# Graph kernel on one core: the zero stores of the query rows move from ScalarE's queue to SyncE's, and the store of a batch's sums is issued one column later

**Trace summary.** The page is one execution under the profiler, slowest core; times in us unless marked ns, Lnnn a source line. Parts: engine busy times, 40 slices in busy tenths (PEclk is TensorE's granted clock), DMA queues, the critical chain, the costliest instruction groups (busy, mean ns, idle before and its releaser), DMA issues. The chain is left out here.

```text
span 5743.9 us, 46208 instructions
## 1 busy us (share of the span) xinstructions
PE 3715.3 (65%) x13468; PEld 2446.7 (43%) x13468; DVE 4526.4 (79%) x7904; ACT 1444.1 (25%) x4020; POOL 3507.9 (61%) x3626
## 2 busy tenths in 40 slices
PE   2777777986666626999997444444444444444899
PEld 1655666873444415666665111112111111112666
DVE  8787888989366626888865899999999999997434
ACT  1333333333333323323321111111111111111422
POOL 3777777777777775433312777777777777775100
PEclk9855555555555557999998677777777777777999
DMA  3544444444433332211113888888888888886200
GB/s 87 159 152 153 149 150 159 145 151 150 150 108 101 111 114 63 68 62 63 60 42 120 260 284 277 287 280 279 287 278 280 284 278 284 282 278 199 66 20 26
DMA packets 328279, 968.57 MB, mean 169 GB/s; under 512 B 84476, under 2 KB 124101, under 8 KB 315994
## 3 DMA queue, kind: packets, MB, share of 16 engines
q0 software_dynamic: 198672, 578.35, 32.8%
q1 hardware_dynamic: 80970, 211.35, 10.4%
q10 hardware_dynamic: 48384, 175.92, 7.9%
HBM read 670.63 MB, written 294.73 MB: 168 GB/s over the span
## 5 line engine op out<-in xcount | busy, mean ns | idle before, releaser
L1803 POOL DMA_INDIRECT big<-keys_values,idx x1674 | 1587.4, 948 | 509.9 <-issue 508.4
L596 POOL DMA_INDIRECT big<-in_edge_attr,big x1568 | 1521.6, 970 | 610.1 <-issue 459.4
L2032 PE MATMUL bank<-big,ident 128*128 128x512 f32 x1674 | 949.0, 732 | 1159.7 <-DVE big L1883 1124.2
L909 PE MATMUL bank<-big,ident 128*128 128x128 f32 x2976 | 1124.9, 481 | 525.4 <-ACT bank L957 507.1
L2032 PEld LDWEIGHTS bank<-big,ident 128*128 128x128 f32 x1674 | 388.2, 239 | 1720.0 <-DVE big L1883 1228.7
L909 PEld LDWEIGHTS bank<-big,ident 128*128 128x128 f32 x2976 | 737.5, 307 | 835.1 <-ACT bank L957 719.6
L957 ACT ACTIVATE bank<-bank,big 128x128 f32<-128x128 f32 x1485 | 508.0, 342 | 1259.9 <-PE bank L909 1255.2
L1905 DVE TENSOR_TENSOR big<-big,bank 128x1536 f32<-128x1536 f32 x279 | 479.5, 1746 | 120.4 <-DMA big<-keys_values,idx 120.4
L648 DVE TENSOR_TENSOR big<-big,bank 128x1024 bf16<-128x1024 bf16 x400 | 484.4, 1211 | 97.6 <-PE bank L855 97.1
L1910 DVE TENSOR_REDUCE big<-big 128x48 f32<-128x1536 f32 x279 | 486.2, 1743 | 0.0
L1915 DVE TENSOR_TENSOR big<-big,bank 128x1536 f32<-128x1536 f32 x279 | 476.9, 1736 | 0.0
(11 more groups left out here) (357 smaller groups left out, 4571.8 us busy)
## 6 DMA issues: line engine op xcount, KB each, us to landing
running_sums<-big ACTq DMA_DIRECT2D x196, 512.0 KB, 2.9
running_attention<-big SPq DMA_DIRECT2D x46, 1632.0 KB, 7.5
queries_by_row<-big ACTq DMA_DIRECT2D x139, 512.0 KB
big<-queries_by_row SPq DMA_DIRECT2D x46, 1536.0 KB, 8.7
big<-keys_values,idx POOLq DMA_INDIRECT x1674, 3.8
big<-in_edge_attr,big POOLq DMA_INDIRECT x1568
keys_values<-big SPq DMA_DIRECT2D x5, 1792.0 KB, 6.8
big<-x_after_layer SPq DMA_DIRECT2D x7, 896.0 KB, 5.5
```

The lines of the kernel that those rows point to most:

```text
L596: pool.indirect_dma_start(out=z.rows[:, r, k, :], out_offset=None, in_=w["edge_attr_128"][:, :], in_offset=bass.IndirectOffsetOnAxis(ap=z. ...
L909: pe.matmul(sum_of(k), lhsT=m.ident[:, :], rhs=z.rows[:, r, k, :], start=False, stop=True, skip_group_check=True).then_inc(s_sum, 1)
L1803: pool.indirect_dma_start(out=kv[:, r, k, :], out_offset=None, in_=t["kv"][:, :], in_offset=bass.IndirectOffsetOnAxis(ap=m.idx2[:, c:c + 1 ...
L2032: mm = pe.matmul(bank[pair % 4][:, :], lhsT=m.ident[:, :], rhs=kv[:, b % RINGK, i * S + j:(i + 1) * S + j + 1:S, D:KW], start=(j == 0), st ...
```

**Old kernel.**

- median of 3 runs: 5744.88 us (5744.24 to 5754.06)
- the profiled execution: 5745.57 us
- its span: 5743.9 us
- busy share of the span: PE, DVE, ACT, POOL: 65%, 79%, 25%, 61%
- gathers of the attribute stage (L596), first and last start: 99.1 and 2141.0 us
- ScalarE's stores of sums (L939), first and last start: 125.4 and 2147.3 us

**Reference program.**

```python
def _L0_gnn_ref(x, edge_index, edge_attr, ...):
    src, dst = edge_index
    in_deg = jnp.minimum(segment_sum(ones, dst, num_nodes), MAX_IN_DEGREE - 1)
    out_deg = jnp.minimum(segment_sum(ones, src, num_nodes), MAX_OUT_DEGREE - 1)
    edge_proj = edge_attr @ W_sum + b_sum
    sum3d = jax.ops.segment_sum(edge_proj, src, num_segments=num_nodes)
    ...
x = x + _L0_gnn_ref(_layernorm(x), edge_index, edge_attr_128, ...)
x = x + _L0_ffn_ref(_layernorm(x), ...)
x = x + _L1_gnn_ref(_layernorm(x), src, dst, ...)
x = x + _L1_ffn_ref(_layernorm(x), ...)
```

**Change tried.** The 140 zero stores leave ScalarE's program. SyncE issues them instead, each behind a wait for the same semaphore (`s_copied`, both halves of batch b copied). They are cut into five blocks (`CLEARED = (0, 20, 72, 100)`, and 100 to 140), which stand in SyncE's program between its waits for keys and tables. The wait for their completion (`s_zero`) also moves to SyncE. In ScalarE's program `store(b - 1)`, now the store of the sums alone, is issued behind the carry copy of the second column of batch b instead of behind the second half's copy.

```diff
@@ constants
+CLEARED = (0, 20, 72, 100)
@@ def sync(sp):
         load_node_inputs(sp, f, w)
+        qz = t["qrow"][0:ROWS, :].rearrange("(p k) d -> p (k d)", p=P)
+
+        def clear_queries(first, end):
+            for b in range(first, end):
+                sp.wait_ge(s_copied, 2 * b + 2)
+                part = slice(b * 1024, min((b + 1) * 1024, RP * D))
+                sp.dma_start(qz[:, part], z.zeros[:, 0:part.stop - part.start]).then_inc(s_zero, 16)
+
         for h in range(1, NP1):
+            clear_queries(*CLEARED[h - 1:h + 1])
             sp.wait_ge(s_lkey, h)
             store_keys(sp, t, later[h - 1], h, s_lkeys)
             sp.wait_ge(s_lkeys, 16 * (h + 1))
             load_places(sp, t, z, h, s_lt1)
+        clear_queries(CLEARED[NP1 - 1], CLEARED[NP1])
         sp.wait_ge(s_tab, 1)
...
+        clear_queries(CLEARED[NP1], ZEROS)
         sp.wait_ge(s_key, 1)
...
         sp.wait_ge(s_trash, 32)
+        sp.wait_ge(s_zero, 16 * ZEROS)
@@ def scalar(act):
             act.dma_start(into[part][:, c:c + GB, :], z.rows[:, b % RING1]).then_inc(s_st[b % RING1], 16)
-            if b < ZEROS:
-                part = slice(b * 1024, min((b + 1) * 1024, RP * D))
-                act.dma_start(qz[:, part], z.zeros[:, 0:part.stop - part.start]).then_inc(s_zero, 16)
@@
                 if k == 0 and b:
                     copy_half(b - 1, 1)
+                if k == 1 and b:
                     store(b - 1)
@@
-        act.wait_ge(s_zero, 16 * ZEROS)
```

More of the change, by code:

```diff
@@ L925, in scalar @@
         into = [t["sums"][P * at:P * (at + n), :].rearrange("(p k) f -> p k f", p=P) for at, n in zip(PART_START, PART_COLS)]
-        qz = t["qrow"][0:ROWS, :].rearrange("(p k) d -> p (k d)", p=P)
         act.wait_ge(s_sum, 2)
```

**Estimate beforehand.** GpSimd's last gather was taken to end the stage. Ring waits of 57.2 + 4.3 less 18.3 us of issue gave a 43.2 us gain, other terms 0: 5745.57 - 43.2 = 5702.4, so 5702 us, range 5690 to 5720.

**Outcome.** The kernel now needs 0.84% less time.

The changed kernel takes **5700.65 us** (median of 4 runs, 5699.01 to 5701.32) against 5747.12 us for the kernel before in the same comparison (4 runs, 5744.24 to 5754.06): ratio 0.9916, 95% interval 0.9904 to 0.9928. The forecast was 5702 us, and faster. It was reckoned from the 5744.88 us of the first three runs of the kernel before; a fourth lifted that median to 5747.12, so the gain reads 46.5 us here. The profiled execution took 5700.41 us, its span is 5698.7 us, 45.2 us less than before (5743.9).

The account below looks back on a forecast made before the run.

Parts of the forecast that it names:

- What bounds: GpSimd's last gather ends the stage, at 10.20 us a batch; ScalarE's and TensorE's running-sum chain costs only through ring waits.
- The chain's saving: ScalarE at each batch's start: zeros off its queue save 0.45 us in 139 batches, 62.6 us of running-sum chain.
- The sum: Whole kernel: 5745.57 less 43.2 us of GpSimd's ring waits gives 5702.4, so 5702 us.
- The replay: The 196 batches recomputed from trace times with the faster chain and ring of four: no GpSimd ring wait left.
- waits of TensorE for gathers: TensorE in the running-sum chain: the remaining 19 us of the chain's 62.6 only make it wait for gathers.
- The store of sums later: ScalarE's store issued about 1.3 us later, landing perhaps 1 to 3 us later still; cost 0.
- Bursts: Overdue zeros on SyncE behind key or table waits, about 4, 8 and 10 stores: cost 0, upper bound 20 us.
- ring waits clustered behind the three bursts: Sign that the forecast is wrong: GpSimd's ring waits return behind SyncE's three runs of overdue zero stores.
- SyncE's order: Zero stores ahead of SyncE's key stores are issued 50, 84 and 113 us before keys or tables: cost 0.
- The rival that nothing would change: GpSimd's ring waits stay because store landings, not the chain, fill the ring: about 5745 us, 4%.
- VectorE: Shadow work due 2 to 4% sooner; busy 92% in its densest stretch, 13 us within its slack: cost 0.
- The rival in which gathers grow: GpSimd's gathers stretch from 0.970 to 1.02 us, 78 us more: 5780 us, slower, 3%.

Follow-up runs that it names:

- e4: Kernel before with a gather ring of six batches instead of four, three shadow-work semaphores merged to make room: 5724.56 us, ratio 0.9958.
- e8: Changed kernel with the gather of each batch's first column left out, seven gathers instead of eight, output differs: 5659.81 us, ratio 0.9852.
- e10: Changed kernel with five idle 128 x 128 copies on ScalarE behind the second half's copy in batches 1 to 140: 5743.06 us, ratio 0.9987.
- e2: Changed kernel with the store of sums back behind the second half's copy, zeros still on SyncE: 5701.38 us, ratio 0.9915.
- e1: Kernel before with both stores, sums and zeros, issued by ScalarE behind the second column's carry copy: 5696.79 us, ratio 0.9907.
- e12: Kernel before with zeros in the old place and the store of sums one column later, both on ScalarE: 5700.6 us, ratio 0.9913.
- e6: Changed kernel with all 140 zero stores put behind the tables in SyncE's program: 5695.93 us, ratio 0.9915.
- e7: Changed kernel with 30 instead of 20 zero stores ahead of SyncE's wait for part two's keys: 5711.2 us, ratio 0.9939.
- e11: Changed kernel with nine idle 128 x 128 copies on ScalarE behind the second half's copy in batches 1 to 140: 5847.55 us, ratio 1.0174.

**Why the prediction was right.**

*What bounds.* "The stage ends by GpSimd's last gather" and "the chain costs time only through the ring waits": shown from three sides, by e4 (a part of the ring waits taken away with the chain as slow as it was), e8 (gathers taken away) and e10 (ring waits put back by time on ScalarE alone).

*The chain's saving.* 0.44 to 0.45 us a batch were foreseen; the first interval went from 1.74 to 1.29 (the median of the first 140 batches, too). That the store of sums would hide in ScalarE's wait was right too; but its move is not needed (e2), and neither is SyncE (e1, e12). The change does the same thing twice.

*The sum.* 43.2 us of ring wait were to go; 41.2 went (43.2 to 2.0). The replay's "no ring wait is left" missed by three waits. The last gather was put near 2098 us and starts at 2096.79. The profiled execution is 45.2 us shorter: besides the ring waits, 2.4 us of shorter gathers, 0.7 us of other idle time and 1 us behind the gathers. The sum had no terms for these 4 us, and they are no larger than what separates runs of one kernel. Of the chain's 62.6 us, 19 were to be lost in waits of TensorE for gathers. The waits grew by 22.7, but the chain ended 53.4 us sooner, so only 9 were lost: that term came out near by its waits, not by what it did to the chain's end. The time does not hang on it, as GpSimd ends the stage.

*The store of sums later.* It lands 0.9 us later at the median; up to 3 more had been allowed for. The longest, 8.2 us against 4.9, is beyond that, and GpSimd waited for it (e6). The rule of the Trainium skill on round robin between queues ("DMA: Bandwidth & Descriptors", Queues, rings and completion order) would have made it twice 2.9; the median of 3.8 is less than that, and so is the 3.9 of the stretch in which nearly every store has zeros 0.4 us ahead of it. A second queue isn't needed for the delay either: in e12, with the zeros ahead in ScalarE's own queue, the median is 3.8 as well (10.1 at most), and in e1, with the zeros behind the sums, it is 2.8.

*Bursts.* Priced at 0 with a bound of 20 us. They held 5, 9 and 12 overdue stores where about 4, 8 and 10 had been reckoned; some 2 us of ring wait stand in the third one, a faint form of the sign "ring waits clustered behind the three bursts". A burst of more than a hundred stores cost nothing (e6).

*SyncE's order.* The keys of part two are now stored at 364.10 us and those of part three at 932.39, sooner than before (374.88 and 958.65), as the columns are, and the tables at 1249.82 (1284.77). Cost 0 was right for these numbers of stores, and e7 shows the edge.

```profile
364.10 0.32 SPq L426 DMA_DIRECT2D keys_by_source<-big  x1
...
932.39 0.32 SPq L426 DMA_DIRECT2D keys_by_source<-big  x1
```

*The rival that nothing would change.* The Trainium skill's rule that another issuing engine saves only the sequencer's time (same page, Issuing engines are not separate DMA queues) holds here: e1 and e12 save the same with every issue left on ScalarE. But that time was all there was to gain, and "usually small" was 0.45 us, 140 times, in a chain.

*VectorE.* In the densest stretch, 25 us sooner than before, it is busy 307.71 of 325 us, or 95%, where 92% plus some 4 had been reckoned:

```profile
936.00:1261.00 325.00, 287.79 (x1917) 257.97 (x1917) 307.71 (x420) 117.09 (x312) 245.37 (x259) 0.50 0.47 157
```

Beside 10.6 us at the stage's start, the same in both kernels, TensorE waits for it 2.2 us in the whole stage, and did 2.1 before.

*The rival in which gathers grow* fell with their mean of 0.969 us. The prediction's 0.983 and 0.988 us of rows 9 divide busy time that is cut at the window's edges by whole counts; the 25 gathers themselves have means of 1.008 and 1.023 us there. The reading stands: with the DMA at 98% they are not longer.

**What to carry to other kernels.**

A DMA issue is an instruction of its engine, here 0.33 us alone and 0.45 right behind another. It costs nothing as long as it ends before the engine's next instruction could start anyway, and what reaches beyond that counts in full where another engine waits. So look for the gap first (here 0.44 us behind the half's copy, 0.89 one column further on) before a second engine is brought in. And when two engines run at almost the same pace, ask which of them ends the stage and by which buffer the other reaches it: the gain was the waits for that buffer (41 us), not the time saved on the chain (53 us at its end).

**What the runs showed that was not expected.**

Back-to-back copies of 128 x 128 on ScalarE follow each other every 0.20 us though one lasts 0.31 (six take 1.30 us in e11), so one more of them costs a third less than its duration; a dose must be checked in the trace before its result is read. A DMA issue on ScalarE runs beside a copy ahead of it (both start at 1382.01 in e1), and in e10 it even starts at 1382.62, ahead of the carry copy at 1383.06 that stands before it in the program: in these traces a DMA issue holds up what comes behind it, but does not wait for the copies ahead of it. How long an issue takes is not fixed: 0.32 us at the median on SyncE, and 1.41 where more than a hundred of 512 KB stand behind each other (e6). And GpSimd's indirect DMA instructions did not get longer with the traffic: 0.964 us each at 158 GB/s, 0.965 at 338.
